# Zero fill, moments and first batch of the route stage rearranged

## The edit

- The 60 zero fills of `sorted_x` leave ScalarE's queue in the attention stage. SyncE issues them in the route stage, one behind each of the first 60 stores of q and k; the source is one row of zeros per partition, repeated in the access pattern. The end of the route stage waits for them, and the scatters of the first attention batch, spread over three sets before, are spread over six like the others.
- The moments of batch b + 2 are no longer taken in one piece between two groups of units: one tile's instruction stands behind each of the 16 low parts of batch b.
- ScalarE's square root and VectorE's inverse deviation are replaced by a power of -0.5 and a Newton step on GpSimd.
- VectorE normalises the first batch; GpSimd the others.
- The weights `wqk` are loaded second; `wv` has a semaphore of its own; the turn of the first batch stands before the sums of the peaks on TensorE; the scaling factors (`balance`) and the moments of batch 1 stand behind the low parts of the turned first batch on VectorE.

```diff
@@ SyncE, route stage
             load_x(0)
+            nc.sync.dma_start(wqk, w["wqk"].rearrange("t p k a c -> p t k a c")).then_inc(wqk_in, 16)
             nc.sync.dma_start(weightsT, w["weightsT"]).then_inc(weightsT_in, 16)
-            load_x(1)
...
-            nc.sync.dma_start(wqk, w["wqk"].rearrange("t p k a c -> p t k a c")).then_inc(weights_in, 16)
-            nc.sync.dma_start(wv, w["wv"]).then_inc(weights_in, 16)
+            load_x(1)
+            nc.sync.dma_start(wv, w["wv"]).then_inc(wv_in, 16)
             for b in range(2, XROWS):
                 load_x(b)
+            sp.wait_ge(no_rows_ready, 1)
+
+            def fill(g):
+                rows_of = scratch["sorted_x"][GROUP_T * P * g:GROUP_T * P * (g + 1)]
+                nc.sync.dma_start(rows_of.rearrange("(t p) d -> p t d", p=P),
+                                  no_rows.unsqueeze(1).to_broadcast([P, GROUP_T, DIM])).then_inc(zero_stored, 16)
...
                                       ).then_inc(parts_out[n], 16)
+                    if pair(b, u) < FILLS:
+                        fill(pair(b, u))
...
             sp.wait_ge(posi_out, 32)
+            sp.wait_ge(zero_stored, 16 * FILLS)
@@ TensorE, route stage
+            pe.wait_ge(consts_in, 16 * N_CONST)
+            pe.wait_ge(const_ready, 1)
+            turn(0)
             pe.wait_ge(peak_ready, 1)
...
-            pe.wait_ge(consts_in, 16 * N_CONST)
-            pe.wait_ge(const_ready, 1)
-            turn(0)
@@ ScalarE, route stage
-            act.wait_ge(weights_in, 32)
+            act.wait_ge(wqk_in, 16)
             nc.scalar.activation(wqk_parts.hi[:].rearrange("p t k a c -> p (t k a c)"),
                                  wqk.rearrange("p t k a c -> p (t k a c)"), ACT.Copy).then_inc(w_hi_ready, 1)
-            guess_std(0)
-            guess_std(1)
             read_turned(0)
@@ GpSimd, route stage
+            def inverse_std(b):
+                at, done = b % 2, LINKS * b
+                pool.wait_ge(var_ready, b + 1)
+                nc.gpsimd.tensor_tensor(rstd[:, at], var[:, at], power, ALU.pow).then_inc(pchain, 1)
+                pool.wait_ge(pchain, done + 1)
+                nc.gpsimd.tensor_tensor(tmp, rstd[:, at], rstd[:, at], ALU.mult).then_inc(pchain, 1)
...
+                nc.gpsimd.tensor_tensor(rstd[:, at], rstd[:, at], tmp, ALU.mult).then_inc(rstd_ready, 1)
...
+            nc.gpsimd.memset(no_rows, 0.0).then_inc(no_rows_ready, 1)
+            pool.wait_ge(const_ready, 1)
+            for b in range(BATCH):
+                inverse_std(b)
+                if b > 0:
+                    normalise(b)
@@ VectorE, route stage
+            def moments(b, steps=range(2 * TT)):
+
                 at = b % 2
+                for n in steps:
+                    t = n % TT
...
+                    if n < TT:
+                        ins = nc.vector.bn_stats(stats[:, at, t], xrow[:, b % XROWS, t])
+                    else:
+                        ins = nc.vector.bn_aggr(mv[:, at, t], stats[:, at, t])
...
+            def normalise_first():
+                dve.wait_ge(rstd_ready, 1)
                 for t in range(TT):
+                    nc.vector.tensor_scalar(xrow[:, 0, t], xrow[:, 0, t], mv[:, 0, t, 0:1], rstd[:, 0, t:t + 1],
+                                            ALU.subtract, ALU.mult).then_inc(xn_ready, 1)
...
             moments(0)
-            inverse_std(0)
+            normalise_first()
             dve.wait_ge(weightsT_in, 16)
             link(nc.vector.tensor_reduce(peak, weightsT, AX.X, ALU.max, apply_absolute_value=True))
             nc.vector.tensor_tensor(peak_qk, peak[:, :, 0], peak[:, :, 1], ALU.mult).then_inc(peak_ready, 1)
-            moments(1)
-            inverse_std(1)
-            balance()
-            dve.wait_ge(consts_in, 16 * N_CONST)
             dve.wait_ge(w_hi_ready, 1)
             wqk_parts.set_lo(nc, np.s_[:], wqk).then_inc(w_ready, 1)
             turned_low(0)
+            balance()
+            moments(1)
+            dve.wait_ge(consts_in, 16 * N_CONST)
             for b in range(BATCH):
                 routed_bits(b)
-                for u in range(4):
+                for u in range(8):
+                    if u == 4:
+                        selected(b)
                     qk_low(b, u)
-                selected(b)
-                for u in range(4, 8):
-                    qk_low(b, u)
+                    if b + 2 < BATCH:
+                        moments(b + 2, (u,))
                 if b + 1 < BATCH:
                     turned_low(b + 1)
-                    if b + 2 < BATCH:
-                        moments(b + 2)
-                    for u in range(8, 12):
+                    for u in range(8, 16):
                         qk_low(b, u)
-                    if b + 2 < BATCH:
-                        inverse_std(b + 2)
-                    for u in range(12, 16):
-                        qk_low(b, u)
+                        if b + 2 < BATCH:
+                            moments(b + 2, (u,))
@@ ScalarE, attention stage
             load_parts(nc.scalar, 0, 1)
-            act.wait_ge(no_rows_ready, 1)
-            for g in range(FILLS):
-                rows_of = scratch["sorted_x"][GROUP_T * P * g:GROUP_T * P * (g + 1)]
-                nc.scalar.dma_start(rows_of.rearrange("(t p) d -> p t d", p=P), no_rows).then_inc(zero_stored, 16)
@@ GpSimd, attention stage
-                    each = TT * NFFF // 3 if i == 0 else TT * NFFF // 6
-                    start = 4 if i == 0 else 1
-                    if start <= s <= 6:
+                    each = TT * NFFF // 6
+                    if 1 <= s <= 6:
...
-                            pool.wait_ge(zero_stored, 16 * FILLS)
```

More of the change, by code:

```diff
@@ L188, in route_stage @@
     stats, mv = ar.take(2, TT, 6), ar.take(2, TT, 2)
-    var, guess, rstd, tmp = ar.take(2, TT), ar.take(2, TT), ar.take(2, TT), ar.take(TT)
+    var, rstd, tmp, power = ar.take(2, TT), ar.take(2, TT), ar.take(TT), ar.take(TT)
+    no_rows = ar.take(DIM)
     def sem(name):
@@ L197, in route_stage @@
     vrows_out = [sem(f"vrows{n}_out") for n in range(2)]
-    consts_in, weights_in, weightsT_in, posi_out = sem("consts_in"), sem("weights_in"), sem("weightsT_in"), sem("posi_out")
-    var_ready, guess_ready, rstd_ready, xn_ready = sem("var_ready"), sem("guess_ready"), sem("rstd_ready"), sem("xn_ready")
+    consts_in, wqk_in, wv_in, weightsT_in, posi_out = (
+        sem("consts_in"), sem("wqk_in"), sem("wv_in"), sem("weightsT_in"), sem("posi_out"))
+    var_ready, rstd_ready, xn_ready = sem("var_ready"), sem("rstd_ready"), sem("xn_ready")
+    no_rows_ready, zero_stored = sem("no_rows_ready"), sem("zero_stored")
     unit_full, act_read, dve_read = sem("unit_full"), sem("act_read"), sem("dve_read")
@@ L208, in route_stage @@
     rank_full, rank_read, posi_ready, table_ready = sem("rank_full"), sem("rank_read"), sem("posi_ready"), sem("table_ready")
-    dchain = sem("dchain")
+    dchain, pchain = sem("dchain"), sem("pchain")
     def bank(n):
         return ps[:, n * CH:(n + 1) * CH]
-    N_CONST = 10
+    N_CONST, FILLS = 10, GROUPS
     QK_UNITS, V_UNITS, TURN_UNITS = 2 * TILES * NCH, TT // 2, 2 * KC
@@ L408, in _ @@
                     if b == 0:
-                        pe.wait_ge(weights_in, 32)
+                        pe.wait_ge(wv_in, 16)
                     for u in range(V_UNITS):
@@ L433, in _ @@
         def _(act):
-            def guess_std(b):
-                act.wait_ge(var_ready, b + 1)
-                nc.scalar.activation(guess[:, b % 2], var[:, b % 2], ACT.Sqrt).then_inc(guess_ready, 1)
             def read_turned(b):
@@ L473, in _ @@
                     read_turned(b + 1)
-                if b + 2 < BATCH:
-                    guess_std(b + 2)
                 for u in range(8, 16):
@@ L482, in _, with normalise @@
         def _(pool):
-            for b in range(BATCH):
+            LINKS = 4
+            def inverse_std(b):
[4 more added lines that the diff above has]
+                nc.gpsimd.tensor_tensor(tmp, rstd[:, at], rstd[:, at], ALU.mult).then_inc(pchain, 1)
+                pool.wait_ge(pchain, done + 2)
+                nc.gpsimd.tensor_tensor(tmp, tmp, var[:, at], ALU.mult).then_inc(pchain, 1)
+                pool.wait_ge(pchain, done + 3)
+                nc.gpsimd.tensor_scalar(tmp, tmp, -0.5, 1.5, ALU.mult, ALU.add).then_inc(pchain, 1)
+                pool.wait_ge(pchain, done + 4)
+                nc.gpsimd.tensor_tensor(rstd[:, at], rstd[:, at], tmp, ALU.mult).then_inc(rstd_ready, 1)
+            def normalise(b):
                 pool.wait_ge(rstd_ready, b + 1)
@@ L492, in _ @@
             link = Chain(dve, dchain)
[L494 to L498, removed]
+            def moments(b, steps=range(2 * TT)):
                 at = b % 2
-                for t in range(TT):
[L501 to L515, removed]
+                for n in steps:
+                    t = n % TT
+                    if n == 0:
```

(33 more changed lines are left out.)

## The program it belongs to

```python
def reference(x, ...):
    xn = _layernorm(x, axis=-1)
    return x + _L0_attn_ref(xn, ...) + _L0_ffn_ref(xn, ...)

def _L0_attn_ref(x, Wq, Wk, Wv, Wo, ...):
    Q, K, V = heads(x @ Wq), heads(x @ Wk), heads(x @ Wv)
    Q1, Q2 = jnp.split(Q, 2, axis=-1)
    K1, K2 = jnp.split(K, 2, axis=-1)
    attn = softmax(Q1 @ K1.T * scaling) - lamb * softmax(Q2 @ K2.T * scaling)
    out = (attn @ V) @ Wo
    return layernorm(out) * gamma + beta

def _fff(x, node_w, node_b, w1, b1, w2, b2):    # for each of q, k, v
    for _ in range(DEPTH):
        score = jnp.einsum('nd,nd->n', xf, node_w[cur]) + node_b[cur]
        cur = 2 * cur + 1 + (score >= 0).astype(jnp.int32)
    # each token then goes through the two-layer network of its leaf
```

## The kernel as it stood

| what | value |
|---|---|
| time, median of 3 (lowest to highest) | 4075.53 us (4073.76 to 4076.94) |
| the profiled execution | 4072.35 us, span 4070.5 us |
| busy share: TensorE, VectorE, ScalarE, GpSimd | 92%, 78%, 68%, 27% |
| mean granted clock of TensorE | 0.965 of full speed |
| route stage | 0 to about 360 us of the span |
| opening of the attention stage | about 360 to 472 us |
| fills of `sorted_x` | 60 DMAs of 512 KB, 7.4 us from issue to landing (median) |
| stores of q and k (`split`) | 64 DMAs of 512 KB, 2.8 us from issue to landing (median) |

### Profiler output for the unedited kernel

The page is one execution under the profiler, slowest core; times in us unless marked ns, Lnnn a source line. Parts: engine busy times, 40 slices in busy tenths (PEclk is TensorE's granted clock), DMA queues, the critical chain, the costliest instruction groups (busy, mean ns, idle before and its releaser), DMA issues. The chain is left out here.

```text
span 4070.5 us, 63429 instructions
## 1 busy us (share of the span) xinstructions
PE 3755.0 (92%) x23714; PEld 1470.7 (36%) x23714; DVE 3159.8 (78%) x5580; ACT 2786.5 (68%) x3267; POOL 1103.3 (27%) x1520
## 2 busy tenths in 40 slices
PE   6998599999999999999999999999999859899999
PEld 4773122222222222222222222222222236578888
DVE  5457599989999998999999899999999413344444
ACT  3441388888888887888888788888888936522221
POOL 3211013204113212310411231032123157662420
PEclk9997699999999999999999999999999979999999
DMA  5546601111011111111111111111101069832320
GB/s 181 188 162 234 221 29 43 38 49 50 27 48 40 38 48 36 42 38 50 32 37 51 32 38 40 48 32 45 43 22 43 22 235 333 254 115 64 100 83 21
DMA packets 224694, 330.88 MB, mean 81 GB/s; under 512 B 29298, under 2 KB 165237, under 8 KB 219781
## 3 DMA queue, kind: packets, MB, share of 16 engines
q1 hardware_dynamic: 173988, 244.61, 18.5%
q0 software_dynamic: 18432, 50.36, 3.8%
q10 hardware_dynamic: 31968, 31.85, 2.4%
HBM read 169.34 MB, written 156.34 MB: 80 GB/s over the span
## 5 line engine op out<-in xcount | busy, mean ns | idle before, releaser
L1616 DVE TENSOR_REDUCE arena<-psum 128x1 f32<-128x512 f32 x4096 | 2558.5, 681 | 218.3 <-PE psum L1282 200.9
L1470 ACT ACTIVATE arena<-psum,exp_scale 128x1024 f32<-128x1024 f32 x2048 | 2157.7, 1110 | 298.8 <-PE psum L1320 288.9
L1282 PE MATMUL psum<-arena 48*128 48x512 f16 x4096 | 1314.1, 394 | 157.9 <-ACT arena L1430 55.9
L1336 PE MATMUL psum<-arena 128*32 128x512 f32 x8200 | 1107.1, 612 | 1.2 <-ACT arena L1470 0.6
L1282 PEld LDWEIGHTS psum<-arena 48*128 48x128 f16 x4096 | 317.1, 93 | 1808.4 <-DVE arena L1616 1487.0
L1320 PE MATMUL psum<-arena 50*128 50x512 f16 x4096 | 901.7, 384 | 15.9 <-ACT arena L1470 9.2
L1510 POOL TENSOR_TENSOR arena<-arena 128x16 f32<-128x16 f32 x129 | 28.4, 220 | 2123.7 <-DVE arena L1626 2123.7
L991 ACT ACTIVATE mix_arena<-psum,mix_arena 128x1024 f32<-128x1024 f32 x64 | 71.3, 1114 | 329.6 <-DVE mix_arena L1011 329.6
L1336 PEld LDWEIGHTS psum<-arena 128*32 128x32 f32 x8200 | 162.2, 108 | 258.0 <-issue 256.5
L1320 PEld LDWEIGHTS psum<-arena 50*128 50x128 f16 x4096 | 214.0, 95 | 94.1 <-ACT arena L1470 79.4
L894 POOL DMA_INDIRECT mix_arena<-scratch_sorted_y,mix_arena x192 | 181.7, 946 | 235.6 <-PE psum L946 169.1
(11 more groups left out here) (168 smaller groups left out, 3315.4 us busy)
## 6 DMA issues: line engine op xcount, KB each, us to landing
arena<-scratch_split SPq DMA_DIRECT2D x762, 64.0 KB
scratch_split<-route_arena SPq DMA_DIRECT2D x64, 512.0 KB, 2.8
scratch_sorted_x<-arena ACTq DMA_DIRECT2D x60, 512.0 KB, 7.4
leaf_arena<-scratch_sorted_x SPq DMA_DIRECT2D x60, 512.0 KB, 5.8
scratch_sorted_y<-leaf_arena SPq DMA_DIRECT2D x60, 512.0 KB, 4.1
leaf_arena<-in_leafw SPq DMA_DIRECT2D x3, 5128.0 KB, 18.9
arena<-in_x SPq DMA_DIRECT2D x18, 512.0 KB, 4.7
scratch_sum<-arena SPq DMA_DIRECT2D x18, 512.0 KB, 3.0
```

Source lines behind the costliest of these rows:

```text
L1282: nc.tensor.matmul(aux_bank[bank], ring[at, slot, 0, m, qt * P:(qt + 1) * P], ring[at, slot, 1, m, c * CH:(c + 1) * CH], start=True, stop=True
L1336: last = nc.tensor.matmul(value_bank[32 * j:32 * j + 32, :], vaug[:, batch % 2, kt, 2 * pair + j % 2, :], prob[:, step % 2, j, :], start=k ...
L1470: nc.scalar.activation(prob[:, step % 2, 2 * h:2 * h + 2, :], score[:, 2 * h:2 * h + 2, :], ACT.Exp, scale=exp_scale[:, s % 2, s // 2:s // ...
L1616: nc.vector.tensor_reduce(halfmax[:, odd, 2 * m + h, qt, c:c + 1], aux_bank[bank], AX.X, ALU.max).then_inc(bank_used[bank], 1)
```

## Forecast, written ahead of the run

The prediction took TensorE, busy 37 of 40 us in steady state, as the bound. Its terms, -44 (shift copy), -14 (batch stalls), -8 (start) and +4 (late stores), summed to -62 us: 4013 us, between 3999 and 4036.

## Measured

Faster: a run takes 1.8% less time than it did.

The changed kernel takes 3999.26 us (median of 4 runs, 3996.77 to 4004.75) against 4074.65 us of the kernel before (4 runs): a ratio of 0.9817, 95% interval 0.9802 to 0.9833. That is 75.4 us less.

The account below looks back on a forecast made before the run.

Parts of the forecast that it names:

- The copy of the shift: Opening of attention: fills leave ScalarE's queue, so its copy comes when the shift is ready; about 44 us saved.
- the loads of that stage meet less traffic: Opening of attention: with the fills gone, loads were also to meet less traffic; no size given.
- Stores that come late in the route stage: Route stage: fills bring the DMA engines to 0.88 with bursts above one; late stores give back 4 us.
- The stall of each batch: Route stage: TensorE loses 2.3 us per batch to VectorE's one-piece moments; spreading them saves 14 us in six batches.
- The start: Start of route stage: first batch's normalised rows ready near 15 us, first low parts about 33 us; 8 us saved.
- The strongest way to the other side: Route stage: fills take 93 us in series with stores the four-deep ring awaits; about 4102 us, no chance given.
- the route stage's batches: Route stage between first and last batch: 14 us saved on stalls, 4 us given back for late stores.

## Review

### Why the prediction was right on the direction and 14 us short

The main cause of the gain is that ScalarE no longer issues the 60 zero fills. With the fills put back into ScalarE's queue and all else as changed, the kernel took 4042.9 us against 3999.3 us, 44 us more; with the fills alone moved to SyncE's queue in the route stage of the kernel before, it took 4031.4 us against 4073.4 us, 42 us less.

- **The copy of the shift, -44 us: right, in size and in cause.** The prediction said that ScalarE, busy issuing its fills, copies the shift late. In the kernel before, ScalarE issued fills from 363 to 460 us and TensorE waited 44.1 us behind it for one copy; the stretch from the first instruction of attention to the first exponentials went from 113.0 to 68.9 us. It is the issuing engine, not the traffic: with the fills issued by SyncE later in the same stage, at up to 244 GB/s beside the attention, the kernel before took 4033.5 us, the same within the noise as with the fills in the route stage. The prediction's remark that the loads of that stage meet less traffic is worth nothing that shows: the row maxima were done as soon after the start of the stage at 336 GB/s as at 104 (47.5 and 47.2 us).
- **Stores that come late in the route stage, +4 us: wrong, the price is nil.** The forecast saw that the DMA engines would be used to 0.88 on the mean and feared bursts above one. They are used to 0.93 (120 to 160 us), and the batches take 36.1 us with the fills and without. The margin is real but narrow: two fills behind each store cost 22 us.
- **The stall of each batch, -14 us: the mechanism was half of it and the size too small.** The prediction put the wait of 2.3 us down to VectorE's moments alone and counted the wait itself. From the first to the last batch the changed kernel gains 17.9 us. With the moments in one piece again, the changed kernel takes 4010.5 us and the wait is 1.4 us; moving only the inverse deviation to GpSimd shortens the batches of the kernel before by 9.3 us and the kernel from 4071.8 to 4063.3 us, so 8.6 of the 17.9 us are left for the moments. In the kernel before, ScalarE's square root stood in line ahead of its reads of the next units and waited 4.25 us for VectorE's variance, so that ready units were read late. And a wait of 2.3 us was followed in three of the five batches in the middle by 8 us at a lower granted clock (0.81 and 0.77 in one), 1.65 us each, 5 us that the sum did not have. In the two kernels whose batches wait 1.4 us, the clock stayed at 1.00 behind these waits.
- **The start, -8 us: right, a little small.** The prediction had the first batch's rows ready earlier, and VectorE's other work as what then holds the start. The first read of the node scores comes 9.9 us earlier. The rows were ready at 16.0 us (forecast: 15), the first low part came at 31.2 us (33), the turn of batch 1 at 42.6 us (44). That VectorE normalises the first batch is worth 10.8 us: with GpSimd in its place the changed kernel takes 4009.2 us against 3998.4 us. The second batch's rows came late, as forecast: TensorE waits 4.5 us for them and then runs at a granted clock of 0.61 for 4 us. With the second batch loaded and its moments taken first, that wait is gone and the kernel takes 3.8 us less.
- **The strongest way to the other side, fills in series with the stores:** it did not come to pass at one fill per store; at two per store a part of it shows (4020.9 us).

The term that was mis-sized is the route stage's batches: -10 us net in the sum, -17.9 us measured. The price of the stores and the size of the stall erred the same way, so that the time still lies in the range, by 0.3 us, is luck. The terms add up to -71.8 us as measured (-9.9, -17.9, +0.1, -44.1) and -62 us as predicted; the 3 us that are left to the 75.4 us between the medians lie within the spread of single runs (6 and 8 us), as the two profiled executions lie 72.1 us apart.

### What to carry to other kernels

Bulk stores belong on a queue whose engine has nothing urgent to do, and between transfers that pace them: one store of 0.5 MB behind each of 60 others of that size was free at 0.93 of the DMA engines, two were not (22 us). When an engine waits, look one step further back than the engine named: a small instruction in the middle of ScalarE's in-order line, here a square root on 8 columns, cost as much as the 4 us piece of VectorE work it waited for (9.3 and 8.6 us). A wait of TensorE may cost more than itself, here 1.65 us more behind three of the waits of 2.3 us, so read the granted clock behind it before summing waits.

### What the runs showed of the hardware

- The granted clock fell behind waits of 2.3 us in some batches and not in others of the same shape, and behind no wait of 1.4 us in the two kernels whose batches have such waits; but in one of these it fell once, to 0.57, behind a wait of 0.8 us. So the length of the wait alone does not decide it. The Trainium skill, TensorE: Matmul & The Clock Gate, Part 1, says that the clock gate has two states, 1.2 GHz for an idle TensorE and 2.4 GHz for a busy one. The traces agree on the two rates: in windows of 0.81 and 0.77, matmuls of one shape start either 0.23 or 0.43 us apart. On idle and busy they agree only in part, as the next point shows.
- In the opening of attention the granted clock is 0.50 in the changed kernel too (360 to 400 us), with TensorE shown as 38.74 of 40 us busy. It costs little there: VectorE is busy 39.35 us in the same window, reading the row maxima.
- DMA stores of 0.5 MB with the zeros repeated from one row land in 4.5 us (median) between the stores of the route stage, against 7.4 us when 60 stores of zeros stood in one queue; the stores beside them took 3.3 us in place of 2.8.
